# The first search of a top-k mask: part of the count moved from VectorE to ScalarE by sign, one exact step more, loops written out

**Profile.** One profiled execution on the slowest core, in us unless ns is written; L12 is line 12 of the kernel. 1 busy time (PEld: TensorE's weight loads), 2 busy tenths in 40 slices (PEclk: granted clock), 3 DMA queues, 4 the chain that ended last, 5 costly groups with the idle time before them and its releaser, 6 DMA issues.

```text
span 3862.5 us, 48132 instructions
## 1 busy us (share of the span) xinstructions
PE 3576.9 (93%) x16947; PEld 2587.2 (67%) x16963; DVE 2430.1 (63%) x3619; ACT 1950.5 (50%) x3269; POOL 2624.0 (68%) x3063
## 2 busy tenths in 40 slices
PE   4884899999999999999999999999999999999999
PEld 1324677777755677777755677777755677777754
DVE  8997666667678577777778577777777222222221
ACT  1005565655553555555554455555553455555550
POOL 2006788888865687887765678887865587878750
PEclk9996899999999999999999999999999999999999
DMA  7005222222336322222236322222235322222122
GB/s 284 0 0 169 91 101 99 99 99 99 101 122 215 109 88 83 87 88 82 84 125 215 105 82 88 88 88 82 82 126 167 111 88 88 82 82 95 70 83 91
DMA packets 163304, 399.50 MB, mean 103 GB/s; under 512 B 11848, under 2 KB 83584, under 8 KB 153216
## 3 DMA queue, kind: packets, MB, share of 16 engines
q1 hardware_dynamic: 163072, 396.52, 29.2%
HBM read 302.10 MB, written 94.37 MB: 103 GB/s over the span
## 4 chain that ended last, share of the span: by engine, by line
PE 38%; POOL 36%; DVE 13%; issue 6%; ACT 3%; DMA 3%; SPq 1%; POOLq 0%; DVEq 0%; ACTq 0%
POOL pl L519 13%; PE pax L1389 9%; PE pst L1362 7%; PE ppv L1462 6%; PE pst L1445 6%; POOL rs L609 5%; PE pax L1425 5%; POOL qkn L612 3%; DVE xr L1009 3%; PE ppv L1468 3%; DVE mx L1149 3%; POOL qkn L614 2%; POOL stage L626 2%; POOL stage L627 2%; POOL vl L630 2%
## 5 line engine op out<-in xcount | busy, mean ns | idle before, releaser
L519 POOL TENSOR_TENSOR pl<-pf,ph 128x1024 fp32r<-128x1024 f32 x512 | 1220.9, 2394 | 223.7 <-ACT pf L842 222.9
L982 DVE TENSOR_SCALAR_CACHE_REDUCE trash<-keys,state 128x2048 uint8<-128x2048 f32 x384 | 899.9, 2344 | 9.9
L1149 DVE TENSOR_REDUCE mx<-pax 128x1 f32<-128x512 f32 x960 | 618.2, 686 | 360.6 <-PE pax L1425 359.8
L836 ACT ACTIVATE ph<-pst 128x1024 fp32r<-128x1024 f32 x512 | 523.1, 1022 | 255.3 <-PE pst L1445 254.7
L1143 DVE TENSOR_REDUCE ss<-sq 128x4 f32<-128x256 f32 x256 | 107.3, 419 | 683.8 <-ACT sq L808 659.8
L842 ACT ACTIVATE pf<-pst 128x1024 f32<-128x1024 f32 x512 | 522.3, 1020 | 1.3 <-DMA out_x<-pf 1.3
L1389 PE MATMUL pax<-wh,xh 128*128 128x384 f32 x1920 | 392.0, 347 | 8.9 <-DVE mx L1149 4.7
L1425 PE MATMUL pax<-sA 65*128 65x512 f32 x960 | 361.0, 445 | 30.0 <-DVE mx L1149 13.9
L1389 PE MATMUL pax<-wl,xh 128*128 128x384 f32 x1920 | 384.1, 339 | 0.0
L1468 PE MATMUL ppv<-pl,vh 128*65 128x512 f32 x1024 | 366.6, 404 | 9.4 <-POOL pl L519 9.0
L1389 PEld LDWEIGHTS pax<-wh,xh 128*128 128x128 f32 x1920 | 338.0, 191 | 40.8 <-ACT vh L812 14.6
(11 more groups left out here) (174 smaller groups left out, 5728.2 us busy)
## 6 DMA issues: line engine op xcount, KB each, us to landing
xl<-xl_scr SPq DMA_DIRECT2D x224, 512.0 KB, 3.6
wh<-w_scr SPq DMA_DIRECT2D x24, 1536.0 KB, 6.3
wl<-w_scr SPq DMA_DIRECT2D x24, 1536.0 KB, 9.7
keys<-in_x SPq DMA_DIRECT2D x32, 512.0 KB, 5.6
xl_scr<-xlo SPq DMA_DIRECT2D x64, 256.0 KB, 3.6
wo<-wo_scr SPq DMA_DIRECT2D x4, 4096.0 KB, 14.4
pf<-out_x SPq DMA_DIRECT2D x64, 256.0 KB, 3.8
out_x<-pf SPq DMA_DIRECT2D x64, 256.0 KB, 3.1
```

The costliest lines, as they stand in the source:

```text
L519: e.tensor_tensor(pl[:, w % 3, :], pf[:, w % 3, :], ph[:, w % 3, :].bitcast(F32), ALU.subtract).then_inc(t_lo, 1)
L836: e.activation(ph[:, w % 3, :], src, ACT.Exp, scale=DH ** -0.5).then_inc(t_eh, 1)
L982: e.tensor_scalar(trash[:], kv, thr_f, None, ALU.is_ge, ALU.add, accum_out=cnt[:, c:c + 1]).then_inc(z_cnt, 1)
L1149: e.tensor_reduce(mx2[:, j // T, j % T, c:c + 1], max_banks(alone, j)[:, c, :], axis=AX, op=ALU.max).then_inc(m_mx, 1)
```

**Timings so far.**

| what | value |
|---|---|
| median of 3 runs | 3856.68 us |
| profiled execution, its own time | 3864.25 us |
| its span | 3862.5 us |
| busy: PE, DVE, ACT, POOL | 93%, 63%, 50%, 68% of the span |
| first search, from the write of the state in its first step to that in its last | 44.4 to 275.7 us |
| granted clock of PE from 100 to 250 us | 1.00 |
| busy in 150 to 200 us: PE, DVE, ACT, POOL | 43.42, 46.46, 0.00, 0.00 us |

**Reference program.**

```python
# x (4, 1024, 1024), s (4, 1024, 1), cond (4, 1024)
def mask_part(s, cond, x, k=10240):
    adj = s * cond[:, None, :] * softmax(x, axis=-1) / sqrt(1024)
    adj[:, diag, diag] = -inf
    flat = adj.reshape(4, 1024 * 1024)
    idx = top_k(flat, k)                  # ties: the lowest index first
    return zeros.at[idx].set(1.0)
x = x + mask_part(s, cond, x)
# then 16-head attention, heads of 64, with conditioned RMS norm
ss = cond @ W_emb + b_emb; scale, shift = split(ss)
xn = rms(x) * g_norm * (1 + scale) + shift
q, k, v = split_heads(xn @ W_qkv); q = rms(q) * g_q; k = rms(k) * g_k
o = softmax(q @ k.T / 8) @ v
x = x + o + o @ W_out
```

**Patch.** In steps 1 to 31 the last 3584 keys of each partition are read by ScalarE: Sign of (candidate - key), summed into one float32 number per partition, which a float32 matmul with the matrix of ones adds to column 0 of the same PSUM bank. VectorE's mask is now "key below candidate" over the first 4608 keys in three pieces, and the ones hold 2.0, so that the bank's total is twice the number below, less a constant for ScalarE's share. A key equal to the candidate adds 0 there, so a 33rd step counts all 8192 keys exactly at the value above the prefix found, and gives `reach`. The copy that kept `reach` in each step is gone. The loops of VectorE and TensorE are unrolled in full, the warming matmuls are 8 and not 12, and the conditioning product is spread over 16 steps and not 8.

```diff
--- before.py
+++ after.py
@@ -55,8 +55,8 @@
     PAIRS = HEADS // 2
     TOPK = 10240
     STEPS = 32
-    UNROLL = 8
-    WARM = 12
+    WARM = 8
+    SHARE = 7 * (N // 2)
     EPS = 1e-6
     HALF = N // 2
     CHUNK = T * N // 4
@@ -177,7 +177,16 @@
 
     mask = xr[1][:].rearrange("p a n -> p (a n)").bitcast(BF16)
     ones = stage[:].rearrange("p a n -> p (a n)").bitcast(BF16)[:, 0:HALF]
-    mask_cuts = [0, 3072, 5632, 7168, T * N]
+    whole_cuts = [0, 3072, 5632, 7168, T * N]
+    part_cuts = [0, 2048, 3584, T * N - SHARE]
+
+    def cuts_of(z):
+
+        return whole_cuts if z in (0, STEPS) else part_cuts
+
+    def masks_before(z):
+        return 0 if z == 0 else len(whole_cuts) - 1 + (z - 1) * (len(part_cuts) - 1)
+
     cond_rows = pf[0:B, 0:2, :]
 
     xres, yout = pf[:, 0, :], pf[:, 1, :]
@@ -205,7 +214,7 @@
     k_max, k_key, k_exp, k_diag = sem("k_max"), sem("k_key"), sem("k_exp"), sem("k_diag")
     passed = sem("passed")
 
-    y_mask, y_sum, y_up = sem("y_mask"), sem("y_sum"), sem("y_up")
+    y_mask, y_act, y_sum, y_up = sem("y_mask"), sem("y_act"), sem("y_sum"), sem("y_up")
 
     z_init, z_cnt, z_sum, z_tot, z_up = (sem(n) for n in ("z_init", "z_cnt", "z_sum", "z_tot", "z_up"))
 
@@ -487,7 +496,7 @@
                             pattern=[[-1, P]], channel_multiplier=1).then_inc(c_pool, 1)
             e.affine_select(out=tri(0), in_=tri(0), compare_op=ALU.is_gt, fill=0.0, base=0,
                             pattern=[[1, P]], channel_multiplier=-1).then_inc(c_pool, 1)
-            e.memset(ones, 1.0).then_inc(c_pool, 1)
+            e.memset(ones, 2.0).then_inc(c_pool, 1)
             e.memset(allp[:], 1.0).then_inc(c_pool, 1)
             e.memset(vh[:].bitcast(F32).rearrange("p a t h d -> p (a t h) d")[:, :, DH:DH + 1], 1.0).then_inc(c_one, 1)
             e.memset(vl[:].bitcast(F32).rearrange("p a t h d -> p (a t h) d")[:, :, DH:DH + 1], 0.0).then_inc(c_one, 1)
@@ -700,6 +709,11 @@
 
         def search_alone(self, b):
             e = self.e
+            kv = keys[:].rearrange("p t n -> p (t n)")
+            for z in range(1, STEPS):
+                e.wait_ge(y_up, 7 * z)
+                e.activation(mask[:, T * N - SHARE:], kv[:, T * N - SHARE:], ACT.Sign, scale=-1.0, bias=thr_f,
+                             accum_out=cnt[:, 0:1]).then_inc(y_act, 1)
             e.wait_ge(c_cnd, 1)
             e.activation(cond_rows[:, 0, :], pst[0:B, 2:4, :].rearrange("b a n -> b (a n)"), ACT.Copy)
             e.activation(cond_rows[:, 1, :], ppv[0:B, :, :].rearrange("b a n -> b (a n)"), ACT.Copy).then_inc(c_rows, 1)
@@ -1000,36 +1014,74 @@
             e = self.e
             self.search_init(b, True)
             kv = keys[:].rearrange("p t n -> p (t n)")
-            parts = len(mask_cuts) - 1
-            with e.Fori(0, STEPS // UNROLL) as q:
-                for r in range(UNROLL):
-                    z = UNROLL * q + r
-                    n = 7 * z
-                    for lo, hi in zip(mask_cuts, mask_cuts[1:]):
-                        e.tensor_scalar(mask[:, lo:hi], kv[:, lo:hi], thr_f, None, ALU.is_ge).then_inc(y_mask, 1)
-                    e.tensor_scalar(bit[:], bit[:], 1, None, ALU.logical_shift_right).then_inc(y_up, 1)
-                    e.tensor_copy(ahead[:, :, 0], state[:, 0:2])
-                    e.wait_ge(y_up, n + 1)
-                    e.tensor_tensor(ahead[:, :, 1], state[:, 0:2], bit[:].broadcast_to([P, 2]),
-                                    ALU.bitwise_or).then_inc(y_up, 1)
-                    e.wait_ge(y_up, n + 2)
-                    e.tensor_scalar(flip2[:], ahead[:, :, 1], 31, -1, ALU.arith_shift_right,
-                                    ALU.bitwise_xor).then_inc(y_up, 1)
-                    e.wait_ge(y_up, n + 3)
-                    e.scalar_tensor_tensor(ahead[:, :, 2], flip2[:], SIGN, ahead[:, :, 1], ALU.bitwise_or,
-                                           ALU.bitwise_xor).then_inc(y_up, 1)
-                    e.wait_ge(y_mask, parts * (z + 1))
-                    e.wait_ge(y_up, n + 4)
-                    e.tensor_copy(state[:], ahead[:, 0, :])
-                    e.wait_ge(y_sum, z + 1)
-                    e.tensor_reduce(tot[:], pst[:, 0, :], axis=AX, op=ALU.add).then_inc(y_up, 1)
-                    e.wait_ge(y_up, n + 5)
-                    e.tensor_scalar(acc[:], tot[:], TOPK - 0.5, None, ALU.is_ge).then_inc(y_up, 1)
-                    wait_apart(e, y_up, n + 6, passed)
-                    e.copy_predicated(reach[:], acc[:], tot[:])
-                    e.copy_predicated(state[:], acc[:].broadcast_to([P, 3]), ahead[:, 1, :]).then_inc(y_up, 1)
-                    wait_apart(e, y_up, n + 7, passed)
-
+            for z in range(STEPS):
+                n = 7 * z
+                self.masks(z, kv, thr_f)
+                e.tensor_scalar(bit[:], bit[:], 1, None, ALU.logical_shift_right).then_inc(y_up, 1)
+                e.tensor_copy(ahead[:, :, 0], state[:, 0:2])
+                e.wait_ge(y_up, n + 1)
+                e.tensor_tensor(ahead[:, :, 1], state[:, 0:2], bit[:].broadcast_to([P, 2]),
+                                ALU.bitwise_or).then_inc(y_up, 1)
+                e.wait_ge(y_up, n + 2)
+                e.tensor_scalar(flip2[:], ahead[:, :, 1], 31, -1, ALU.arith_shift_right,
+                                ALU.bitwise_xor).then_inc(y_up, 1)
+                e.wait_ge(y_up, n + 3)
+                e.scalar_tensor_tensor(ahead[:, :, 2], flip2[:], SIGN, ahead[:, :, 1], ALU.bitwise_or,
+                                       ALU.bitwise_xor).then_inc(y_up, 1)
+                e.wait_ge(y_mask, masks_before(z + 1))
+                e.wait_ge(y_up, n + 4)
+                wait(e, y_act, z)
+                e.tensor_copy(state[:], ahead[:, 0, :])
+                e.wait_ge(y_sum, z + 1)
+                e.tensor_reduce(tot[:], pst[:, 0, :], axis=AX, op=ALU.add).then_inc(y_up, 1)
+                e.wait_ge(y_up, n + 5)
+                e.tensor_scalar(acc[:], tot[:], float(2 * (N * N - TOPK) + 1 - (P * SHARE if z else 0)), None,
+                                ALU.is_le).then_inc(y_up, 1)
+                e.wait_ge(y_up, n + 6)
+                e.copy_predicated(state[:], acc[:].broadcast_to([P, 3]), ahead[:, 1, :]).then_inc(y_up, 1)
+                e.wait_ge(y_up, n + 7)
+            self.search_last(kv)
+
+        def masks(self, z, kv, below):
+
+            for lo, hi in zip(cuts_of(z), cuts_of(z)[1:]):
+                self.e.tensor_scalar(mask[:, lo:hi], kv[:, lo:hi], below, None, ALU.is_lt).then_inc(y_mask, 1)
+
+        def search_last(self, kv):
+
+
+
+
+            e, n = self.e, 7 * STEPS
+            lo, hi, up = flip2[:, 0:1], flip2[:, 1:2], ahead[:, 1, 1:2]
+            e.tensor_scalar(lo, prefix, 0xFFFF, None, ALU.bitwise_and)
+            e.tensor_scalar(hi, prefix, 16, None, ALU.logical_shift_right).then_inc(y_up, 1)
+            e.wait_ge(y_up, n + 1)
+            e.tensor_scalar(lo, lo, 1, None, ALU.add).then_inc(y_up, 1)
+            e.wait_ge(y_up, n + 2)
+            e.tensor_scalar(bit[:], lo, 16, None, ALU.logical_shift_right).then_inc(y_up, 1)
+            e.wait_ge(y_up, n + 3)
+            e.tensor_tensor(hi, hi, bit[:], ALU.add)
+            e.tensor_scalar(lo, lo, 0xFFFF, None, ALU.bitwise_and).then_inc(y_up, 1)
+            e.wait_ge(y_up, n + 4)
+            e.tensor_scalar(hi, hi, 16, None, ALU.logical_shift_left).then_inc(y_up, 1)
+            e.wait_ge(y_up, n + 5)
+            e.tensor_tensor(up, lo, hi, ALU.bitwise_or).then_inc(y_up, 1)
+            e.wait_ge(y_up, n + 6)
+            e.tensor_scalar(bit[:], up, 31, -1, ALU.arith_shift_right, ALU.bitwise_xor).then_inc(y_up, 1)
+            e.wait_ge(y_up, n + 7)
+            e.scalar_tensor_tensor(ahead[:, 1, 2:3], bit[:], SIGN, up, ALU.bitwise_or, ALU.bitwise_xor).then_inc(y_up, 1)
+            e.wait_ge(y_up, n + 8)
+            self.masks(STEPS, kv, ahead[:, 1, 2:3].bitcast(F32))
+            e.wait_ge(y_sum, STEPS + 1)
+            e.tensor_reduce(tot[:], pst[:, 0, :], axis=AX, op=ALU.add).then_inc(y_up, 1)
+            e.wait_ge(y_up, n + 9)
+            e.tensor_scalar(acc[:], tot[:], float(2 * (N * N - TOPK) + 1), None, ALU.is_le)
+            e.tensor_scalar(reach[:], tot[:], -0.5, float(N * N), ALU.mult, ALU.add).then_inc(y_up, 1)
+            e.memset(carry[:], 0.0)
+            e.wait_ge(y_up, n + 10)
+            e.copy_predicated(thr, acc[:], ahead[:, 1, 2:3]).then_inc(y_up, 1)
+            e.wait_ge(y_up, n + 11)
 
         def ties(self, b, c):
             e, n = self.e, F_STEPS * b
@@ -1045,7 +1097,12 @@
             e.tensor_reduce(neq[:], ppv[:, 0, 4:8], axis=AX, op=ALU.add).then_inc(f_dve, 1)
             e.tensor_reduce(pre[:], ppv[:, 0, 0:4], axis=AX, op=ALU.add).then_inc(f_dve, 1)
             e.wait_ge(f_dve, n + 6)
-            e.scalar_tensor_tensor(r0[:], pre[:], neq[:], reach[:], ALU.subtract, ALU.add).then_inc(f_dve, 1)
+            ties = neq
+            if b == 0:
```

(41 more changed lines are left out.)

**Outcome.** Run time went down by 1.6%.

The kernel after the change takes 3792.62 us (median of 4 runs, 3791.16 to 3801.95) against 3856.65 us before; the ratio is 0.9839, 95% interval 0.9821 to 0.9856. It is faster, as forecast, but by more than forecast: 3811 us was predicted and 3801 us was the low end of the range.

What follows compares the result with a forecast made beforehand. VectorE was taken to limit the serial search: 52 us from 29 steady steps, plus 1.5 and 5, less 8.9, make about 50 us, taken as 46; forecast 3811 us, 8 in 10 between 3801 and 3824.

Steps and rivals of the forecast that it cites:

- The search is on the path, and VectorE was its limit: First search: its 231 us lie wholly on the path; VectorE limits a 7.18 us step, comparisons falling from 4.88 to 2.9 us.
- ScalarE's Sign takes 3.3 us: In each shared search step, ScalarE's pass over 3584 keys takes 3.3 us, at a slope of 0.84 ns, ending at 3.5 us.
- The step after the change: Steady search step: 5.4 us from state to state, 1.8 us less than before, so 52 us over 29 steps.
- The reduce: In a steady search step it starts at 4.2 us, with VectorE ready at about 3.9 us and ScalarE's count at 3.5 us.
- The float32 matmul that adds ScalarE's count: On TensorE in each shared search step, between ScalarE's count and the reduce: costs 0.6 us.
- The end of the step: From the reduce to the new state in a steady search step: 1.2 us, one predicated copy less than 1.31 us.
- 4 us were taken off for two engines reading the same tile: Shared search steps: the gain of about 50 us was taken as 46, since ScalarE and VectorE read the same tile together.
- The first two shared steps gain 5 us: The step after the first, held back by ScalarE's weight copies until near 49.0 us, and the next gain some 5 us.
- The exact step costs 8.6 us, and 0.3 us in the ties: Added step at the search's end: small operations 1.7, comparisons 4.9, sum and decision 2 us; plus 0.3 us in the ties.
- The way to be slower, a fall of TensorE's clock: With 8 warming matmuls TensorE's clock falls in the search: step 7.9 us, kernel 3879 us; slower given a chance of 0.02.
- the loop's ends: At the end of the search loop, a saving of some 1.5 us.

**Why the prediction had the right direction and too small a gain.**

**What caused the 64 us.** ScalarE's Sign count of 3584 of the 8192 keys shortened each of 31 serial search steps. With all keys back on VectorE and everything else of the change kept, the kernel took 3855.7 us, ratio 0.9995 (0.998 to 1.001) to the kernel before, and its step 6.82 us; with the share it takes 3792.62 us and the step is 4.96 us. The rest of the change about pays for itself: the unrolled loops and small edits save 0.36 us a step (7.18 to 6.82 us), and the added exact count costs 8.6 us once. Nothing hides the search, so its 61.9 us (end of search 275.99 us before, 214.14 us after) pass to the end.

**The search is on the path, and VectorE was its limit: right.** A step took 7.18 us, 4.88 us of it comparisons, and these became 2.88 us, forecast 2.9 us.

**ScalarE's Sign takes 3.3 us: right, but not by the working given.** It takes 3.28 us, and 2.85 and 3.71 us with shares of 3072 and 4096 keys, which is the slope of 0.84 ns a key that was used. The two rows it was said to come from, 1.15 us for 1024 elements and 1.90 us for 2048, give 0.73 ns and so 3.0 us for 3584: the second row is a Copy without a per-partition bias or an accumulation, another kind of instruction. With 3.0 us ScalarE's count would have been added at 3.8 us, before the 3.9 us at which VectorE was put, and the step would have come to 5.1 us. The Trainium skill, ScalarE: Activation LUTs, section "What ACT_TABLE_LOAD costs", gives about 280 ns + 0.833 ns an element for an activation with a per-partition bias, an estimate of 3.27 us for 3584; the trace agrees.

**The step after the change: 5.4 us forecast, 4.96 us measured. This is the term that was mis-sized.** Over 29 steady steps the 0.44 us are 12.8 us, the largest part of the 18 us between the forecast and the measured time. It has two parts:
- The reduce was put at 4.2 us after the last state; it comes at 3.87 us. The float32 matmul that adds ScalarE's count was priced at 0.6 us, from a trace row at 286 us. In that stretch (285 to 287 us) TensorE's granted clock was 0.50, after an idle stretch; in the steady search steps it is 1.00, and the pair takes 0.38 us. In the kernel after, the same pair takes 0.59 us at 51.49 us, where the clock of 50 to 55 us is 0.58. From the end of ScalarE's count to the reduce it is 0.46 us with the gaps, 0.14 us under the price. ScalarE is done 3.41 us after the last state, where 3.5 was put, and 3.5 and 0.6 us make 4.1, not 4.2. Even with this matmul priced right VectorE holds the reduce to about the same time: its last small operation ends 3.82 us after the last state.
- The end of the step was put at 1.2 us, one copy less than 1.31 us; it is 1.09 us. The comparison of the total used to end at 159.46 us and the next operation to start at 159.62 us, a gap of 0.16 us; after the change the gap is 0.04 us (125.94 to 125.98). The gap before the next comparison pass also went from 0.16 to 0.03 us. The two waits that gave these gaps had a loop's running count as their value and a semaphore increment of their own behind them; the unrolled loop waits on constants, without the increment. The running count alone does not make the gap: other waits of the same old loop have it too, and no increment, and behind them the gap is 0.03 to 0.04 us (158.21 to 158.25, and 159.28 to 159.31 before the comparison of the total). So the traces point to the increment; no run took it out alone.

**4 us were taken off for two engines reading the same tile: wrong.** No run here shows such a cost, and the forecast gave no row for it. Sign takes 3.27 us at 48.08 us, where VectorE does not read the keys, and 3.28 us beside the comparisons; VectorE's comparisons take 2.88 us beside Sign in the steady steps and 2.88 us at 43.96 us, before Sign starts. The Trainium skill, SBUF — State Buffer, section "SBUF: two separate sides", says that among the engines only the port pair shared by VectorE and GpSimd causes contention, and that ScalarE never waits. The trace agrees on both: beside GpSimd at 46 to 54 us three of VectorE's small operations take 2.2 us each, and Sign takes 3.27 us.

**The first two shared steps gain 5 us, the first held back by ScalarE's weight copies: nearly right in size, wrong in the cause.** They gained 4.0 us (13.5 to 11.0 and 8.2 to 6.7 us). ScalarE did start its Sign behind the weight copies, at 48.08 us, but its count was added at 52.08 us, and the reduce started at 53.83 us, when VectorE's small operations, slowed beside GpSimd, were done. ScalarE's lateness told in the next step: TensorE, idle for 3.99 us until that first count came, ran at a granted clock of 0.57 to 0.58 from 50 to 62 us, and the reduce waited 0.75 us for it.

**The exact step costs 8.6 us, and 0.3 us in the ties: right.** It takes 8.6 us in the trace, and the one more small operation in the ties puts the next one off by 0.25 us. Without the exact step the count of ties starts 0.05 us after the last state, and the kernel took 3780.46 us.

**The way to be slower, a fall of TensorE's clock: a real mechanism with its condition not met.** With 8 warming matmuls the clock is 1.00 in the steady steps. Without any it is 0.50 to 0.67 from 62 to 150 us, a step at 0.50 takes 6.42 us and the kernel 3810.91 us: 18 us lost, and still faster than before the change. With 12 the kernel takes 3790.59 us, no measurable difference from 8 in the median.

**The sum again with the measured terms:** 29 steps of 7.18 - 4.96 us give 64.4 us, the loop's ends some 1.5 us, the two early steps 4.0 us, less 8.6 us for the exact step: 61.3 us, against 61.9 us in the traces (the start of the search came 0.5 us earlier). The other 2 us of the median lie in the remainder of the kernel, which differs between executions by up to 22 us (3564.6 to 3586.5 us over eight profiled kernels). Longer executions have a lower mean granted clock (0.966 in the longest of 13 of the old kernel, 0.971 in the shortest); why it differs, no run here was made to find.

**What to carry to other kernels.**

When one engine sets the length of a serial step, split its elementwise pass with an idle engine and size the split so that both paths reach the next common operation together: here 512 keys either way cost 0.33 or 0.42 us per step, 10 to 12 us in all. Price each small operation from a row in the same clock state as the place where it will run: here the float32 matmul took 0.59 us at the low clock and 0.38 us at the high one, and nine sums 3.80 and 2.20 us. Where a step waits for several engines, ask which of them comes last before naming the cause: in the first shared step it was not the late ScalarE but VectorE beside GpSimd. In a chain that repeats 31 times, gaps of a tenth of a microsecond between operations are terms of the sum.

**What the runs showed of the hardware that was not expected.**

- Waits with a semaphore increment of their own behind them left gaps of 0.16 us between dependent VectorE operations; waits without it left 0.03 to 0.04 us, against a loop's running count and against constants alike. With all keys on VectorE this and one copy less made a step 0.36 us shorter (7.18 to 6.82 us).
- Filler matmuls had no graded effect on the step: with none the granted clock was 0.50 to 0.67 from 62 to 150 us and a step took 6.42 us; with 8 and with 12 it was 1.00 and a step took 4.96 us, even though the twelve run until the next step's first sums.
- The early stretch was the exception: from 50 to 62 us the clock was 0.57 to 0.58 with 8 and 1.00 with 12, and the step after ScalarE's first Sign took 6.7 us with 8 (from 54.9 us) and 5.9 us with 12 (from 56.4 us). The number of fillers is not the only difference: with 12 the step before it began 1.5 us later, that step's comparisons ran beside GpSimd (4.98 us in place of 2.88 us), and TensorE's wait for ScalarE's first count was 0.81 us and not 3.99 us. With 8 and no exact step, where those comparisons took 4.98 us as well and that wait was 1.22 us, the clock was 0.75 from 50 to 55 us and 0.50 from 55 to 62 us.
